# Block attention on one Trainium2 core: queries and keys as three bfloat16 parts, all nine part products in one 128-row product per head

## The chip, the cores and the metric

The kernel runs on one core of one Trainium2 chip. The metric is the device time of one execution in microseconds (us). The engines are named as the profile names them: PE is TensorE, PEld its weight loads, DVE is VectorE, ACT is ScalarE, POOL is GpSimd, SP is SyncE. PE, ACT and the others run at the same time, each in its own order, and wait for one another by semaphores.

## What is computed

Input x has 4 batches of 512 positions of 256 numbers, float32. Four blocks follow one another, each with a layer norm ahead and a residual add behind: latent attention, a mixture of experts, block attention, and the same mixture of experts again. The change touches the block attention alone:

```python
def _L0_attn_b_ref(hidden_states, Wq, Wk, Wv, Wo, Wg1, Wg2, o_norm_weight):
    N_HEADS = 32; HEAD_DIM = 8; CHUNK = 32; TOPK = 4        # S = 512, NC = 16 chunks
    q, k = _rope(q), _rope(k)                               # q, k, v = x @ W.T, [B, S, 32, 8]
    kmean = k.reshape(B, NC, C, H, D).mean(axis=2)
    gate = jnp.einsum('bshd,bnhd->bhsn', q, kmean)          # future: -1e30, own chunk: +1e30
    _, topk_idx = jax.lax.top_k(gate, TOPK)
    ...
    scores = jnp.einsum('bshd,bthd->bhst', q, k) * scale
    scores = jnp.where(allowed, scores, NEG)                # chosen chunks and causal
    p = jax.nn.softmax(scores, axis=-1)
    o = jnp.einsum('bhst,bthd->bshd', p, v)
    ...                                                     # rms norm per head, gate, @ Wo.T
```

## The kernel before, in words

`block_attention()` starts with a stage that loads and turns weights, normalizes batch 0 and fills constants (lines 1200 to 1293). One barrier ends it. Then every engine runs its own version of the same list of parts: `opening`, `round_of(b)` in a loop, `closing`. A part has 48 steps (STEPS) and deals with half of the heads (16) of one batch. In a part up to three jobs run interleaved: the heads of this half are scored (`score`), the queries and keys of the next half are made (`make`), and the half before is finished (`finish`). The first part only makes (378 to 426 us of the trace); eight parts score (426 to about 1001 us), seven of which also make; the last two only finish. Which step a piece of work stands at is a table of numbers, lines 1310 to 1348: START = [0, 10, 20, 31] is the step at which each of the four tiles of 128 positions of the next half begins, and the other numbers are steps counted from there (ROWS, KK, KQ, SPLIT, PROT, PCOPY, CHO) or from the start of the part (OG, RECIP, PROOT, XADD).

**Making.** For a tile, PE projects (L1440), DVE multiplies with the rotation table (L1747 to L1749), POOL adds the two halves into `rot` (L1929). `split` on DVE writes of each number the float32r rounding (L1761) and the remainder (L1764) into `rows`; POOL copies them within `rows` (L1937 to L1940) so that one query row of 64 numbers holds, against one key row of 64, high times high, high times low, low times high and low times low of 8 numbers each, then 4 numbers for the row maximum (MROW) and 16 for the choice of chunks (SROW: the query's mark times the key's chunk, one-hot, L1930). `turn_rows` turns `rows` on PE: eight heads a time, in four products with 128 columns each, two heads side by side (L1477); f = 0 and 1 are keys, f = 2 and 3 queries. ACT takes each out of PSUM: keys by two operations on 64 partitions each (`keep_keys`, L1657), since in `KT` each head has 128 rows of which 64 stay zero; queries by one (`keep_queries`, L1663). All four use one PSUM bank, T1, so each turning waits until ACT has emptied it.

**Scoring.** A pair of heads takes six steps. `first_pass` (L1494, mask L1496) computes scores for the row maximum, which DVE takes (`maximum`, L1822), two PSUM banks by turns. `split_maximum` (L1833, L1834) splits it, `turn_maximum` (L1506) turns it and ACT (`keep_maximum`, L1678) writes it as four rows into `QT`. Ten steps behind, `second_pass` (L1525, mask L1529) computes the scores again, turned, with the maximum subtracted within the product, and ACT takes the exponential (L1693), two banks by turns. `values` (L1546) multiplies with the values. All score products are float32r with 128 rows.

**Finishing.** DVE normalizes, POOL takes roots (L1949, four operations at the steps PROOT, 2.9 us each), DVE multiplies at the steps OG, PE turns and projects, DVE adds to x. DVE's reciprocals for the gate stand at RECIP.

## Time and profile before

| what | value |
|---|---|
| median of 3 runs | 1202.43 us (1196.23 to 1203.11) |
| the profiled execution's own time | 1205.18 us |
| its span in the profile | 1203.4 us |
| busy over the span: PE, PEld | 952.6 us (79%), 676.3 us (56%) |
| busy over the span: DVE, ACT, POOL | 804.8 us (67%), 600.6 us (50%), 407.9 us (34%) |
| block attention, entry stage | from 344.1 to 377.8 us |
| block attention, first part (makes only) | 378 to 426 us |
| block attention, the eight scoring parts | 426 to 1001 us |

A span is the time from the first instruction to the last. An engine's busy time is the time in which one of its instructions runs; PE's instructions overlap in its pipeline, so the starts of its instructions tell more than their durations. The granted clock (PEclk) is given as a share of 2.4 GHz. The rest of the span, latent attention, the experts and the output, runs code that the change doesn't touch.

### The profile page before, as it was taken

How to read it: one execution, taken by the hardware profiler on the slowest of the kernel's cores; microseconds unless marked ns; L12 is line 12 of the kernel's file. 1: busy time of each engine (PE TensorE's matmuls, PEld its weight loads, DVE VectorE, ACT ScalarE, POOL GpSimd, SP SyncE). 2: the span in 40 equal slices, each digit the busy share in tenths (PEclk: the TensorE clock that was granted, in tenths of full speed). 3: DMA queues.
4: the chain of work that ended last, by engine and by line, in shares of the span. 5: the costliest groups of instructions: out<-in, count | busy, mean ns of one | idle time of the engine just before them, and what ended most of it. 6: DMA issues, size and time to landing. Idle time of an engine off the chain costs nothing. (4 is left out here: it accounts for less than half of the span.)

```text
span 1203.4 us, 21454 instructions
## 1 busy us (share of the span) xinstructions
PE 952.6 (79%) x6296; PEld 676.3 (56%) x6296; DVE 804.8 (67%) x3761; ACT 600.6 (50%) x1267; POOL 407.9 (34%) x512
## 2 busy tenths in 40 slices
PE   3478895699413689999999989999999994698970
PEld 2356564488311456666666656666666662557860
DVE  2989967343455658879787786987969772563342
ACT  2354552178302336666656655666666662125760
POOL 1444424352650211133250422513325034136144
PEclk9788988799755579999999999999999997589995
DMA  7900000539520000000000000000000000516854
GB/s 251 278 1 1 2 1 27 179 120 308 159 68 1 1 1 1 1 1 2 2 1 2 2 4 1 2 2 1 2 1 2 1 1 1 158 46 236 298 180 134
DMA packets 70650, 74.55 MB, mean 62 GB/s; under 512 B 6905, under 2 KB 66434, under 8 KB 70530
## 3 DMA queue, kind: packets, MB, share of 16 engines
q1 hardware_dynamic: 64386, 56.33, 14.5%
q0 software_dynamic: 6144, 16.79, 4.4%
q8 instruction: 55, 0.90, 0.3%
q14 instruction: 65, 0.53, 0.1%
HBM read 38.23 MB, written 34.87 MB: 61 GB/s over the span
## 5 line engine op out<-in xcount | busy, mean ns | idle before, releaser
L1822 DVE TENSOR_REDUCE b_negmax<-b_bank 128x1 f32<-128x384 f32 (+3 forms) x384 | 225.6, 590 | 95.3 <-PE b_bank L1496 93.9
L1693 ACT ACTIVATE b_PT<-b_bank 128x512 f32<-128x512 f32 x320 | 190.7, 598 | 156.6 <-PE b_bank L1529 152.9
L1494 PE MATMUL b_bank<-b_KT,b_QT 128*128 128x128 f32 (+3 forms) x512 | 189.3, 414 | 17.6 <-DVE b_negmax L1822 12.9
L1525 PE MATMUL b_bank<-b_QT,b_KT 128*128 128x512 f32 (+3 forms) x512 | 153.1, 360 | 0.3 <-ACT b_PT L1693 0.3
L1494 PEld LDWEIGHTS b_bank<-b_KT,b_QT 128*128 128x128 f32 x512 | 91.0, 196 | 81.6 <-DVE b_negmax L1822 44.7
L1929 POOL TENSOR_TENSOR b_rot<-b_rotA,b_rotB 128x256 f32<-128x256 f32 x32 | 23.3, 730 | 319.1 <-DVE b_rotB L1749 319.1
L507 DVE COPY f_w_now<-f_w 128x512 f32 x124 | 54.2, 437 | 86.0 <-PE a_bank L355 38.2
L1477 PE MATMUL b_bank<-b_identr,b_rows 128*128 128x128 f32 x512 | 94.2, 309 | 14.4 <-ACT b_QT L1663 7.6
L1949 POOL TENSOR_TENSOR b_rms<-b_ms,minus_half 128x16 f32<-128x16 f32 x32 | 92.2, 2902 | 21.5 <-DVE b_ms L1877 21.5
L1496 PE MATMUL b_bank<-b_identb,b_tri 128*128 128x128 bf16 (+1 forms) x384 | 96.5, 251 | 0.0
L1477 PEld LDWEIGHTS b_bank<-b_identr,b_rows 128*128 128x128 f32 x512 | 74.8, 206 | 32.6 <-issue 11.1
L1440 PE MATMUL b_bank<-b_WT,hT 128*128 128x512 f32 x128 | 79.0, 707 | 15.8 <-PEq L89 15.8
L1546 PE MATMUL b_bank<-b_PT,b_VA 128*32 128x512 f32 (+3 forms) x1024 | 88.4, 441 | 0.0
L1657 ACT ACTIVATE b_KT<-b_bank 64x512 fp32r<-64x512 f32 x128 | 75.4, 589 | 25.9 <-PE b_bank L1477 25.2
L547 POOL DMA_INDIRECT sorted_x<-f_h,f_index x64 | 64.0, 1000 | 69.6 <-DVE f_index L484 51.0
L1525 PEld LDWEIGHTS b_bank<-b_QT,b_KT 128*128 128x128 f32 x512 | 86.4, 199 | 1.0 <-ACT b_PT L1693 0.5
L1529 PE MATMUL b_bank<-b_tri,b_identb 128*128 128x256 bf16 (+1 forms) x320 | 84.5, 264 | 0.0
L1496 PEld LDWEIGHTS b_bank<-b_identb,b_tri 128*128 128x128 bf16 x384 | 37.3, 97 | 45.9 <-issue 28.1
L1807 DVE MATCH_REPLACE8 b_mk<-b_find,b_gm 128x16 f32<-128x16 f32 x384 | 56.3, 159 | 0.0
L1663 ACT ACTIVATE b_QT<-b_bank 128x512 fp32r<-128x512 f32 x64 | 38.4, 599 | 35.2 <-PE b_bank L1477 34.2
L558 POOL DMA_INDIRECT f_h<-sorted_y,f_index x32 | 31.6, 987 | 65.7 <-DMA sorted_y<-f_xs 56.6
L914 DVE MATCH_REPLACE8 f_xs<-a_find,f_xs 128x64 f32<-128x64 f32 x256 | 49.9, 210 | 0.0
(274 smaller groups left out, 2101.7 us busy)
## 6 DMA issues: line engine op xcount, KB each, us to landing
f_xs<-sorted_x SPq DMA_DIRECT2D x28, 512.0 KB, 7.3
sorted_y<-f_xs SPq DMA_DIRECT2D x28, 512.0 KB, 7.7
sorted_x<-zeros SPq DMA_DIRECT2D x14, 512.0 KB, 6.0
f_w<-in_L_ffn_Wrt_up_dram SPq DMA_DIRECT2D x32, 128.0 KB, 2.8
f_w<-in_L_ffn_Wrt_down_dram SPq DMA_DIRECT2D x32, 128.0 KB, 2.8
x<-ttn_a_hidden_states_dram SPq DMA_DIRECT2D x4, 512.0 KB, 6.0
out_dram<-x SPq DMA_DIRECT2D x4, 512.0 KB, 4.6
f_xs<-sorted_x SPq DMA_DIRECT2D x4, 384.0 KB, 9.3
```

Source lines behind the costliest of these rows:

```text
L547: pool.indirect_dma_start(sorted_x[u][:, :], bass.IndirectOffsetOnAxis(ap=self.index[:, u, s, i:i + 1], axis=0), self.hs[:, u * self.HALF ...
L1440: mm = pe.matmul(T0, hT[:, c, i * P:(i + 1) * P], WT[:, c, other, :, :].rearrange("p n o -> p (n o)"), start=(c == 0), stop=(c == DC - 1))
L1477: mm = pe.matmul(T1[:, k * P:(k + 1) * P], rows[:, hd:hd + 2, :].rearrange("p h r -> p (h r)"), identr[:, :], start=True, stop=True)
L1494: pe.matmul(o[:, k, :], QT[:, p, i * P:wd], KT[:, 2 * p + a, 0:wd], start=(k == 0), stop=True, skip_group_check=True)
L1496: pe.matmul(o[:, :, P * i:wd], tri[:, :], identb[:, None, :].broadcast_to([P, len(heads), P]), start=False, stop=True, skip_group_check=Tr ...
L1525: pe.matmul(o, K[:, 2 * q + a, j * P:(j + 1) * P], Q[:, q, j * P:T], start=(len(at) == 1), stop=True, skip_group_check=True)
L1529: pe.matmul(o, identb[:, :], tri[:, None, :].broadcast_to([P, len(at), P]), start=False, stop=True, skip_group_check=True).then_inc(s_s2, 1)
L1546: mm = pe.matmul(V0[32 * s:32 * s + 32, j * P:T], VA[:, j, hd * NV:hd * NV + 32], PT[:, r0[s // 2] + s % 2, AT[j]:AT[j] + T - P * j], star ...
L1657: cp = act.activation(KTn[r, 8 * f + a:8 * f + 7 + a:2, i * P:(i + 1) * P], T1[r, :].rearrange("p (k t) -> p k t", k=4), ACT.Copy)
L1693: act.activation(PT[:, r0:r0 + len(heads), c0:c0 + wd], bank[:, sbank[(N2 * p + n) % 2], 0:wd * len(heads)].rearrange("p (h w) -> p h w", ...
L1822: dve.tensor_reduce(negmax[:, p % 2, i, heads[0]:heads[0] + len(heads)], bank[:, rbank[n % 2], 0:wd * len(heads)].rearrange("p (h w) -> p ...
L1949: pool.tensor_tensor(rms[:, k * HH:(k + 1) * HH], ms[:, k * HH:(k + 1) * HH], minus_half[:, 0:1].broadcast_to([P, HH]), ALU.pow).then_inc( ...
```

## The change

Every query and key number becomes a sum of three bfloat16 numbers (high, mid, low) instead of two float32r ones. A head's row grows from 64 to 128 bfloat16 numbers: three blocks of 32, of which 24 are used (nine part products of 8 numbers), then the 4 numbers for the maximum and the 16 for the choice. One head fills the 128 rows alone, so `QT` has a plane for each head instead of one for each pair, and `KT` needs no zero halves.

- `split` (DVE): four operations on 128x256, each waiting for the one before by a link (cast, subtract, cast, subtract), into new tiles `third` and `rest`. It no longer writes to `rows` and no longer waits for PE's turning of the tile before.
- POOL: one copy of 1152 numbers (keys, after which `s_ck` is signalled) and three of 384 (queries, then `s_cp`), instead of four of 128; the wait for PE's turning of the tile before (`s_tq`) stands here now. PE's first turning waits for `s_ck`, the third for `s_cp`.
- PE: `turn_rows` does eight bfloat16 transposes where there were four float32r products; `turn_maximum` does four bfloat16 products; the products of both passes are bfloat16, as many and as wide as before.
- ACT: `keep_keys` one operation with 1024 numbers (was two with 512), `keep_queries` one with 1024 (was 512), `keep_maximum` 1024 (was 512).
- `choose` (DVE) gets waits for `s_tq`.
- Entry stage: the three fills of zero halves and ones in `KT` (L1271 on POOL, L1282 and L1287 on DVE) and the cast of the identity go; POOL fills `rows` (128x4096 bfloat16, was 128x1024 float32).
- Steps: OG [32, 34] becomes [37, 39], RECIP's first 37 becomes 40, PROOT [20, 25, 27, 29] becomes [19, 22, 28, 33].

```diff
-            QTs = sb(ctx, "b_QT", [P, 2, NPR, T], F32R)
-            KTs = sb(ctx, "b_KT", [P, 2, HH, T], F32R)
+            QTs = sb(ctx, "b_QT", [P, 2, HH, T], BF16)
+            KTs = sb(ctx, "b_KT", [P, 2, HH, T], BF16)
...
-            rows = sb(ctx, "b_rows", [P, 2 * HH, HR], F32R)
+            rows = sb(ctx, "b_rows", [P, 2 * HH, P], BF16)
+            third = sb(ctx, "b_third", [P, 2 * HH, BLK], BF16)
+            rest = sb(ctx, "b_rest", [P, 2 * HH, HDB])
...
-                    pool.memset(KTs[HR:P, :, 0:HH:2, :].bitcast(F32), 0.0).then_inc(s_g3, 1)
+                    pool.memset(rows[:, :, :], 0.0).then_inc(s_g3, 1)
...
-                    dve.memset(KTs[0:HR, :, 1:HH:2, :].bitcast(F32), 0.0)
                     dve.memset(find[:, :, :], NONE)
                     dve.memset(kmean[:, :, :], 0.0)
-                    dve.tensor_copy(identr[:, :], ident[:, :])
-                    dve.wait_ge(s_g3, 1)
-                    dve.memset(KTs[HR + MROW:HR + MROW + 2, :, 0:HH:2, :].bitcast(F32), 1.0)
...
+            turned = T1.bitcast(BF16)
...
-            OG = [32, 34]
-            RECIP = [37, 43, 45, 46]
+            OG = [37, 39]
+            RECIP = [40, 43, 45, 46]
...
-            PROOT = [20, 25, 27, 29]
+            PROOT = [19, 22, 28, 33]
...
-                        pe.wait_ge(s_cp, t + 1)
+                        pe.wait_ge(s_ck, t + 1)
...
-                    for k in range(4):
-                        hd = 8 * f + 2 * k
-                        mm = pe.matmul(T1[:, k * P:(k + 1) * P],
-                                       rows[:, hd:hd + 2, :].rearrange("p h r -> p (h r)"), identr[:, :],
-                                       start=True, stop=True)
+                    for k in range(8):
+                        mm = pe.transpose(turned[:, k * P:(k + 1) * P], rows[:, 8 * f + k, :], identb[:, :])
...
-                        pe.matmul(o[:, k, :], QT[:, p, i * P:wd], KT[:, 2 * p + a, 0:wd], start=(k == 0), stop=True,
+                        pe.matmul(o[:, k, :], QT[:, 2 * p + a, i * P:wd], KT[:, 2 * p + a, 0:wd], start=(k == 0), stop=True,
...
-                    for a in range(2):
-                        r = slice(HR * a, HR * (a + 1))
-                        cp = act.activation(KTn[r, 8 * f + a:8 * f + 7 + a:2, i * P:(i + 1) * P],
-                                            T1[r, :].rearrange("p (k t) -> p k t", k=4), ACT.Copy)
-                    cp.then_inc(s_tk, 1)
+                    act.activation(KTn[:, 8 * f:8 * f + 8, i * P:(i + 1) * P],
+                                   turned.rearrange("p (k t) -> p k t", k=8), ACT.Copy).then_inc(s_tk, 1)
...
-                    act.activation(QTn[:, 4 * f:4 * f + 4, i * P:(i + 1) * P],
-                                   T1.rearrange("p (k t) -> p k t", k=4), ACT.Copy).then_inc(s_tqs, 1)
+                    act.activation(QTn[:, 8 * f:8 * f + 8, i * P:(i + 1) * P],
+                                   turned.rearrange("p (k t) -> p k t", k=8), ACT.Copy).then_inc(s_tqs, 1)
...
+                    r, q = slice(MROW, SROW), 2 * (p % NPR)
+                    act.activation((QT if p >= 0 else QTn)[r, q:q + 2, :], o[r, None, :].broadcast_to([4, 2, T]),
+                                   ACT.Copy).then_inc(s_mts, 1)
...
+                        dve.wait_ge(s_cp, t)
+                    hi, mid, lo = (third[:, :, HDB * k:HDB * (k + 1)] for k in range(3))
+                    link(dve.tensor_copy(hi, rot[:, :, :]))
+                    link(dve.tensor_tensor(rest[:, :, :], rot[:, :, :], hi, ALU.subtract))
+                    link(dve.tensor_copy(mid, rest[:, :, :]))
+                    dve.tensor_tensor(lo, rest[:, :, :], mid, ALU.subtract).then_inc(s_lo, 1)
...
+                        if above(t):
+                            pool.wait_ge(s_tq, t * 4)
                         pool.tensor_tensor(tock[:, :], unit[:, :], unit[:, :], ALU.mult)
...
+                        pool.tensor_copy(rows[:, 0:HH, 0:MROW].rearrange("p h (k r) -> p h k r", k=3)[:, :, :, 0:3 * HDB],
+                                         third[:, HH:2 * HH, None, 0:3 * HDB].broadcast_to([P, HH, 3, 3 * HDB])).then_inc(s_ck, 1)
+                        for k in range(3):
+                            cp = pool.tensor_copy(rows[:, HH:2 * HH, BLK * k:BLK * k + 3 * HDB].rearrange("p h (j e) -> p h j e", j=3),
+                                                  third[:, 0:HH, None, HDB * k:HDB * (k + 1)].broadcast_to([P, HH, 3, HDB]))
+                        cp.then_inc(s_cp, 1)
```

**DVE, the split of the tile that begins at step 0 of a scoring part, before** (`b_negmax` is the row maximum, `b_mrow` its split form; a wait is named by its semaphore, `b_dve` is a link to DVE's own last instruction):

```order
L1822 TENSOR_REDUCE b_negmax<-b_bank 128x1 [waits b_s1] x2
L1761 CAST b_rows<-b_rot 128x16x8 [waits b_tq,b_rot]
L1761 CAST b_rows<-b_rot 128x16x8 [waits b_tq]
L1764 TENSOR_TENSOR b_rows<-b_rot,b_rows 128x16x8 [waits b_dve]
L1764 TENSOR_TENSOR b_rows<-b_rot,b_rows 128x16x8
L1822 TENSOR_REDUCE b_negmax<-b_bank 128x1 [waits b_s1]
L1833 CAST b_mrow<-b_negmax 128x4x2 [waits b_mx]
L1834 TENSOR_TENSOR b_mrow<-b_negmax,b_mrow 128x4x2 [waits b_dve]
```

**The same place after:**

```order
L1814 TENSOR_REDUCE b_negmax<-b_bank 128x1 [waits b_s1] x2
L1752 CAST b_third<-b_rot 128x32x8 [waits b_cp,b_rot]
L1753 TENSOR_TENSOR b_rest<-b_rot,b_third 128x256 [waits b_dve]
L1754 CAST b_third<-b_rest 128x32x8 [waits b_dve]
L1755 TENSOR_TENSOR b_third<-b_rest,b_third 128x32x8 [waits b_dve]
L1814 TENSOR_REDUCE b_negmax<-b_bank 128x1 [waits b_s1]
L1825 CAST b_mrow<-b_negmax 128x4x2 [waits b_mx]
L1826 TENSOR_TENSOR b_mrow<-b_negmax,b_mrow 128x4x2 [waits b_dve]
```

The split is four instructions as before, each twice as wide, with three links where there was one; its waits for PE's turning (`b_tq`) give way to one for POOL's copies of the tile before (`b_cp`). The maximum's split stands right behind, as before.

**POOL, two tiles of a part that also finishes, before** (`b_rms` are the roots, `b_tock` a small filler ahead of the copies, `b_sig` the gate):

```order
L1929 TENSOR_TENSOR b_rot<-b_rotA,b_rotB 128x256 [waits b_qt,b_tq,b_lo,b_rp]
L1930 CAST b_rows<-b_onehot 128x16x16
L1935 TENSOR_TENSOR b_tock<-b_unit 128x1 [waits b_lo]
L1937 COPY b_rows<-b_rows 128x16x8
L1938 COPY b_rows<-b_rows 128x16x8
L1939 COPY b_rows<-b_rows 128x16x8
L1940 COPY b_rows<-b_rows 128x16x8
L1919 TENSOR_TENSOR b_sig<-b_sig,b_unit 128x128 [waits b_ga]
L1949 TENSOR_TENSOR b_rms<-b_ms,minus_half 128x16 x3
L1929 TENSOR_TENSOR b_rot<-b_rotA,b_rotB 128x256 [waits b_qt,b_tq,b_lo,b_rp]
```

**The same place after:**

```order
L1921 TENSOR_TENSOR b_rot<-b_rotA,b_rotB 128x256 [waits b_qt,b_tq,b_lo,b_rp]
L1922 CAST b_rows<-b_onehot 128x16x16
L1945 TENSOR_TENSOR b_rms<-b_ms,minus_half 128x16
L1930 TENSOR_TENSOR b_tock<-b_unit 128x1 [waits b_tq,b_lo]
L1931 COPY b_rows<-b_third 128x16x3x24
L1934 COPY b_rows<-b_third 128x16x24 x3
L1911 TENSOR_TENSOR b_sig<-b_sig,b_unit 128x128 [waits b_ga]
L1945 TENSOR_TENSOR b_rms<-b_ms,minus_half 128x16
L1921 TENSOR_TENSOR b_rot<-b_rotA,b_rotB 128x256 [waits b_qt,b_tq,b_lo,b_rp]
L1922 CAST b_rows<-b_onehot 128x16x16
```

One root now stands between the rotation's add and the copies of a tile, ahead of them, and one behind; the copies are four as before, of 1152 and three times 384 numbers, and wait for `b_tq` too.

**PE, around the first turning of a tile while a pair is scored, before** (`b_mx` is DVE's maximum, `b_mr` its split form, `b_tqs` ACT's copy of the queries before):

```order
L1506 MATMUL b_bank<-b_identr,b_mrow 128x128 [waits b_mr]
L1506 MATMUL b_bank<-b_identr,b_mrow 128x128 x3
L1494 MATMUL b_bank<-b_KT,b_QT 128x384 [waits b_mx]
L1496 MATMUL b_bank<-b_identb,b_tri 128x128
L1477 MATMUL b_bank<-b_identr,b_rows 128x128 [waits b_tqs,b_cp]
L1477 MATMUL b_bank<-b_identr,b_rows 128x128 x3
L1494 MATMUL b_bank<-b_KT,b_QT 128x384 [waits b_mx]
```

**The same place after:**

```order
L1501 MATMUL b_bank<-b_identb,b_mrow 128x128 [waits b_mr]
L1501 MATMUL b_bank<-b_identb,b_mrow 128x128 x3
L1489 MATMUL b_bank<-b_KT,b_QT 128x384 [waits b_mx]
L1491 MATMUL b_bank<-b_identb,b_tri 128x128
L1474 MATMUL b_bank<-b_identb,b_rows 128x128 [waits b_tqs,b_ck]
L1474 MATMUL b_bank<-b_identb,b_rows 128x128 x7
L1489 MATMUL b_bank<-b_KT,b_QT 128x384 [waits b_mx]
```

The products stand where they stood; the turning is eight instead of four and waits for `b_ck`, POOL's first copy, instead of `b_cp`.

## Rows read from the trace of the kernel before

**Rows 1.** Windows of the opening part and the scoring parts: busy us (count), PEclk, DMA share, GB/s
```profile
378.00:426.00 48.00, 32.97 (x99) 20.68 (x99) 23.57 (x196) 17.30 (x34) 10.22 (x32) 0.57 0.00 1
426.00:1001.00 575.00, 545.79 (x3894) 364.08 (x3894) 457.77 (x2076) 356.28 (x658) 165.28 (x262) 0.98 0.01 1
```

**Rows 2.** Waits from 426 to 1001 us: who waited for whom, us in total, times, longest
```profile
ACT b_PT L1693 <- PE b_bank L1529: 152.7, 195, 3.4
DVE b_negmax L1822 <- PE b_bank L1496: 93.9, 101, 4.6
...
PEld b_bank L1494 <- DVE b_negmax L1822: 44.7, 93, 1.1
...
DVE b_rows L1761 <- PE b_bank L1477: 12.0, 12, 1.5
...
PEld b_bank L1477 <- ACT b_QT L1663: 7.5, 14, 0.8
```

**Rows 3.** Timeline of the stage's entry: start us, us, engine, line, what [idle before]
```profile
347.62 9.05 DVE L151 TENSOR_SCALAR h<-x,ln_mv,ln_rstd 128x256 f32<-128x256 f32 x4 [1.50 <-POOL ln_rstd L161]
347.64 6.92 POOL L1271 MEMSET b_KT<- 64x8192 f32 x1
...
358.32 6.88 DVE L1282 MEMSET b_KT<- 64x8192 f32 x1 [1.65 <-issue]
...
362.76 0.57 ACT L1243 ACTIVATE b_WT<-b_bank 128x512 f32<-128x512 f32 x1
...
367.45 6.88 DVE L1287 MEMSET b_KT<- 2x8192 f32 x1 [1.75 <-issue]
...
376.14 0.11 DVE L1291 MEMSET b_VA<- 128x64 f32 x1
...
377.79 3.75 PE L1440 MATMUL b_bank<-b_WT,hT 128*128 128x512 f32 x4 [15.76 <-PEq L89]
```

**Rows 4.** Timeline of PE alone, 949.8 to 951.7 us, steady scoring
```profile
949.85 0.48 PE L1525 MATMUL b_bank<-b_QT,b_KT 128*128 128x512 f32 x1
...
950.20 0.48 PE L1494 MATMUL b_bank<-b_KT,b_QT 128*128 128x256 f32 x2
...
950.56 0.64 PE L1506 MATMUL b_bank<-b_identr,b_mrow 128*128 128x128 f32 x4
951.04 0.45 PE L1525 MATMUL b_bank<-b_QT,b_KT 128*128 128x384 f32 x2
...
951.37 0.42 PE L1494 MATMUL b_bank<-b_KT,b_QT 128*128 128x384 f32 x1
...
951.67 0.48 PE L1525 MATMUL b_bank<-b_QT,b_KT 128*128 128x256 f32 x2
```

**Rows 5.** Timeline of PE at 182 us: nine bfloat16 products, 720 columns together
```profile
182.37 0.22 PE L302 MATMUL a_bank<-f_chosen,f_before 128*128 128x144 bf16 x1 [1.36 <-DVE f_chosen L462]
182.43 0.43 PE L305 MATMUL a_bank<-f_chosen,f_ones 128*128 128x128 bf16 x8
```

**Rows 6.** Groups by line and form: count | busy us, mean ns | idle before
```profile
L1678 ACT ACTIVATE b_QT<-b_bank 4x512 fp32r<-4x512 f32 x64 | 37.8, 591 | 5.4 <-PE b_bank L1506 3.9
...
L807 ACT ACTIVATE f_xs<-f_xs 128x1024 f32<-128x1024 f32 x16 | 16.9, 1058 | 20.3 <-POOL f_xs L997 20.3
...
L1764 DVE TENSOR_TENSOR b_rows<-b_rot,b_rows 128x128 fp32r<-128x128 f32 x64 | 15.8, 289 | 1.1
...
L1761 DVE CAST b_rows<-b_rot 128x128 fp32r<-128x128 f32 x64 | 13.7, 234 | 17.4 <-PE b_bank L1477 13.8 <-POOL b_rot L1929 3.3
...
L1930 POOL CAST b_rows<-b_onehot 128x256 fp32r<-128x256 f32 x32 | 15.5, 485 | 0.0
...
L1937 POOL CAST b_rows<-b_rows 128x128 fp32r<-128x128 f32 x32 | 9.3, 289 | 0.0
```

**Rows 7.** Timeline of DVE and POOL at 597.6 us
```profile
597.62 1.04 POOL L1944 TENSOR_TENSOR b_sq<-b_O 128x512 f32<-128x512 f32 x1
597.72 0.97 DVE L1833 CAST b_mrow<-b_negmax 128x8 fp32r<-128x8 f32 x1
```

54 lines of the change are left out of this document (20 added, 34 removed), and 2 rows, old and new, of the table sems.

## The prediction, made before the changed kernel had run

> **What bounds the kernel now.** I read the windows first, to see which stretch the change touches and how full it is. The change lives in block attention: an entry stage up to 377.8 us, a part that only makes queries and keys (378 to 426), and eight scoring parts (426 to 1001). In the scoring parts PE is busy 546 of 575 us at a granted clock of 0.98 of 2.4 GHz, DVE 458, ACT 356, POOL 165 [rows 1]. PE's busy time counts its pipeline, so I then read the waits. DVE waits 94 us for PE's scores (101 times of 384) and another 12 us at L1761 for PE's turning, ACT waits 153 us for PE, and PE's next score product waits 45 us for DVE's maximum [rows 2]. So the pace passes between PE and DVE: more often DVE waits for PE, but DVE alone would need 458 of the 575 us. PE made faster can take away DVE's waits, 94 + 12 = 106 us, and no more.
>
> Third, the timeline of the entry. DVE fills `KT` with zeros and ones by two operations of 6.88 us, POOL by one of 6.92 us. DVE's last small fill ends at 376.25, ACT's last operation already at 362.76 + 0.57 = 363.33, and PE starts its first projection at 377.79 [rows 3]. DVE ends the stage.
>
> **The change part by part.** The sum is made against the profiled execution's own time, 1205.2 us, of which 1203.4 us are its span; it is 0.23% above the median of the runs, 1202.4.
>
> *Entry.* Both DVE fills go, with the idle 1.65 and 1.75 us ahead of them [rows 3]: DVE would end about 17 us sooner. DVE's first `h` operation started at 347.62, and the four took 9.05 us because the first stood until POOL's fill of 6.92 us was over [rows 3]. POOL now fills 4096 numbers in the place of 8192: half, 3.5 us. That moves `h` and what PE and ACT do behind it earlier, by 3.4 us at most; the weights' loads may hold PE, so I count 1 for it. What is late next is ACT, at 363.3 less 1 = 362.3. The 1.5 us from the end of the stage to PE's start stay (376.25 to 377.79), so PE would start at 363.8. 377.8 - 363.8 = 14.0; with all 3.4 us of `h` it would be 16.4, with none 13. I take **-14.5**.
>
> *Opening part.* One tile follows the other as a chain at half clock (0.57) [rows 1]. In the chain of a tile stand the split, POOL's copies, two turnings of keys with ACT's copies, projection and rotation. POOL: 128 numbers take 0.29 us, 256 take 0.485 [rows 6], 1.53 ns for each more, so the first copy of 1152 takes 0.29 + 1024 x 1.53 = 1.86 us; at the rate of POOL's fill (6.92 us for 8192, [rows 3]) it would be 1.0. Four copies took 1.2 us; now keys wait 1.86, +0.7. The query copies, three of 0.68 us, are needed two turnings later and lie beside them. ACT: an operation with 512 numbers takes 0.59 us (the maximum's copy), one with 1024 took 1.06 [rows 6], so two of 0.59 become one of 1.06: -0.12 each, twice. Queries +0.47 each, of which only the last tile's two are on the path. Four tiles times (0.7 - 0.24) plus 0.9: **+2.5**, between 0 and +8.
>
> *PE in the scoring parts.* From start to start in steady running: 512 columns and their mask of 128 take 0.35 us (949.85 to 950.20), two of 256 and a mask of 256 0.36, 384 + 128 and a mask of 256 0.33, 384 and a mask of 128 0.30, four turnings of the maximum with 128 columns 0.48 [rows 4]. The bfloat16 products of the router are the nearest rows of what comes: the first ended at 182.59, the last at 182.86, with 576 columns between, each with a weight load of its own: 0.47 ns a column, 0.06 us for 128 [rows 5]. A column per cycle at 2.4 GHz would be 0.42 ns. At 0.47 the first kind takes 0.30, the second 0.36, the third 0.36 (no gain), the fourth 0.24, the turning 0.24. A pair has four, two, two and two of these, one turning and one group of 2 x 128 with 256 mask columns (0.24 now; before it I count it as 0.32, twice the turning's 0.12 a product and a mask): 4 x 0.05 + 2 x 0.06 + 0.24 + 0.08 = 0.64 us; at 0.42 ns it is 0.95. Over 64 pairs 41 to 61 us; I take 50. Row turning: 8 x 0.06 = 0.48 against 4 x 0.12 = 0.48, nothing, if a transpose runs as these products do. PE gives up 50 us; it pays where DVE waits for PE. DVE still needs its 458 us, and the two take turns in being late, so I count two thirds: **-34**, between -10 and -61.
>
> *DVE's split.* Before: casts of 0.23 and subtractions of 0.29 on 128 numbers, two each, 1.05 us [rows 6]. After: the same four with 256 numbers: at least 1.05, at most 2.1; I take 1.5, since the fixed part is not doubled, and 0.05 for the added links. +0.5 over 28 tiles is +14, of which I count **+10**, as DVE does still wait at times. The wait at L1761, 12 us [rows 2], goes; what is late next is the same reduction that waits for PE, so **-7**. The turning's wait now stands on POOL, whose copies come four steps (6 us: 575 / 384 = 1.5 us a step) ahead of the first turning: 1.9 us of copy fit. Behind the waiting copy on POOL are the gate's add, the roots and the next rotation, nothing that is due within two steps.
>
> *ACT.* Keys -0.12 x 2, queries +0.47 x 2 for a tile, the maximum +0.47 for each of 64 pairs: +50 us in all (28 tiles x 0.7 = 20, 64 x 0.47 = 30), 356 becomes 406 of about 550. ACT waits 153 us for PE, which hides most of it. Where it does not: PE's fourth turning waits for ACT to empty T1 after the third; it already waits there, 7.5 us in 14 times [rows 2]. Each gets up to 0.47 longer: 28 x 0.47 = 13. I take **+6**. The maximum's copy stands two steps (3 us) ahead of its reader and is hidden by that.
>
> *POOL against DVE.* At 597.62 POOL began an operation of 1.04 us, and a cast of 8 numbers on DVE that began 0.1 later took 0.97 us [rows 7], where a cast of 128 takes 0.23 [rows 6]: it stood until POOL was done, as `h` did in the entry. POOL's copies grow from 1.2 to 1.86 + 3 x 0.68 = 3.9 us a tile, and the tile that begins at step 0 has the maximum's cast and subtraction one step behind the split. I count 0.7 us in seven parts, **+5**. The steps OG, RECIP and PROOT move by up to five steps within a part and cost nothing, since PE reads the result at step 41, two steps behind.
>
> On the last item the Trainium skill, page "SBUF — State Buffer", section "SBUF: two separate sides", goes further: the shared ports are an exclusive lock, held for a whole instruction, and a DVE operation with two SBUF inputs takes it too. By that rule the subtractions and the products at OG would stand as well, and the item would be about twice as large, the sum 5 us more; the casts agree with the rule, and no row here shows the two-input case.
>
> Sum: 1205.2 - 14.5 + 2.5 - 34 + 10 - 7 + 6 + 5 = 1173.2, against the median 0.23% less: **1170 us**.
>
> **The rivals.**
> 1. *PE's saving pays in full.* For it: DVE waits 106 us for PE. Against: in 93 places PE waits for DVE. -61 in the place of -34, and ACT's 6 hidden: 1137; half way there 1150 is already likely.
> 2. *DVE is the bound and PE's saving is worth little.* Only -10 of the 34: 1194. For it: DVE's load rises to about 480 us while PE's falls.
> 3. *Transposes don't run at 0.06 us.* Then eight take twice the time of four: 0.48 us more in each of 4 x 28 turnings, 54 us of PE, two thirds on the path: +36, 1206. Nothing in the trace shows a bfloat16 transpose. Against: the bfloat16 products with weights of their own run at 0.06 each [rows 5], and a transpose has the same 128 columns.
> 4. *The slower side: POOL holds DVE.* POOL's copies cover 3.9 us of a tile's 20 us. If in each of 28 tiles two DVE operations that read SBUF fall into them and wait 1 us each, DVE loses 56 us in the place of 5, and it is then the engine that sets the pace: 1170 + 51 = 1221. It decides from 0.8 us a tile and operation on. Against: most DVE operations behind a split read PSUM, and the split stands in three of four tiles several steps away from the maximum's cast.
> 5. *The clock falls.* PE's work shrinks by 50 of 546 us and more of it is turning. With the opening's 0.57 [rows 1] in the place of 0.98, PE's columns would take 1.7 times as long, far more than 100 us: above 1290. Against: PE's waits stay short and scattered, as the 0.98 beside 29 us of idle time shows.
>
> The Trainium skill, page "TensorE: Matmul & The Clock Gate", section "Part 4: PE-mode transpose", says that transposes don't count as busy for the clock; by that rule the float32r turning products have helped to hold the clock up here, and their going would be rival 5; no row here shows a stretch in which transposes alone decide.
>
> **How the numbers follow.** Forecast 0.50 (its own range 1155 to 1188), rival 1 0.17, rival 2 0.15, rival 3 0.08, rival 4 0.08, rival 5 0.02. About 1% is what a measurement of this kernel can tell from no change, that is below 1190.4 or above 1214.5. Faster: 0.48 of the forecast, 0.17, and 0.10 of rivals 2 and 3, 0.75. Slower: rivals 4 and 5, 0.10. The same: 0.15. The range takes rival 1 from 1140 on and rivals 2 and 3 up to 1203.
>
> **What would show it.** PE's first projection would start at 363 to 364 us; if it doesn't, the entry term is wrong. Score groups of 512 columns with a mask of 128 should stand 0.30 apart or less, and eight transposes 0.5 us; 0.9 is rival 3. The windows of the scoring parts should show some 554 us, DVE about 480 busy, and DVE's wait for scores down from 94 to about 60; near 94 with PE's wait for DVE unchanged would refute the PE term. DVE casts and subtractions of 0.5 us and more beside POOL's copies are rival 4. I am wrong in the main if the scoring parts take 575 us or more.

## The result and the profile after

The changed kernel takes 1193.07 us in the median of 10 runs (1192.06 to 1195.27), the one before on the same chip 1201.73 (10 runs, 1195.20 to 1204.05): ratio 0.9943, interval 0.9922 to 0.9963. It is 8.7 us faster where 32 were forecast. The profiled execution has a span of 1191.3 us, 12.1 less than before.

Windows of the changed kernel: entry stage, opening part, scoring parts.

```profile
core 0: us, PE busy (x) PEld busy (x) DVE busy (x) ACT busy (x) POOL busy (x), PEclk, DMA share, GB/s
342.00:359.30 17.30, 6.52 (x30) 5.00 (x30) 8.78 (x19) 3.94 (x8) 7.62 (x20) 0.60 0.24 64
359.30:406.00 46.70, 27.54 (x162) 15.93 (x162) 25.38 (x196) 19.36 (x26) 16.21 (x32) 0.72 0.01 1
406.00:983.00 577.00, 491.37 (x4257) 290.50 (x4321) 475.11 (x2070) 388.88 (x597) 207.27 (x262) 0.96 0.01 2
```

Against [rows 1], the scoring parts take 577 us where they took 575, although PE is busy 54 us less in them. DVE is busy 17 us more, ACT 33, POOL 42, and the granted clock is 0.96 where it was 0.98. Everything gained was gained ahead of them. Timeline of the entry after:

```profile
345.53 4.93 DVE L151 TENSOR_SCALAR h<-x,ln_mv,ln_rstd 128x256 f32<-128x256 f32 x4 [1.50 <-POOL ln_rstd L161]
345.55 3.51 POOL L1272 MEMSET b_rows<- 128x4096 bf16 x1
...
352.59 0.11 DVE L1287 MEMSET b_VA<- 128x64 f32 x1
...
357.27 0.57 ACT L1244 ACTIVATE b_WT<-b_bank 128x512 f32<-128x512 f32 x1
...
359.34 2.05 PE L1437 MATMUL b_bank<-b_WT,hT 128*128 128x512 f32 x2 [2.80 <-PEq L89]
```

Against [rows 3], `h` waits 3.5 us for POOL's fill where it waited 6.9, DVE ends at 352.7 and is no longer last, ACT ends at 357.84, and PE starts at 359.34 (before: 377.79). Waits of the changed kernel from 406 to 983 us:

```profile
ACT b_PT L1686 <- PE b_bank L1524: 129.7, 156, 4.0
DVE b_negmax L1814 <- PE b_bank L1491: 89.2, 82, 5.0
PEld b_bank L1489 <- DVE b_negmax L1814: 85.3, 115, 2.5
PE b_bank L1489 <- DVE b_negmax L1814: 42.2, 45, 2.2
...
PEld b_bank L1474 <- ACT b_QT L1655: 23.8, 24, 1.7
...
PE b_bank L1474 <- ACT b_QT L1655: 19.5, 22, 1.6
```

Against [rows 2], DVE waits nearly as long for scores (94 before), PE's products wait 85 us for DVE's maxima where they waited 45, and the turnings wait for ACT 24 us where they waited 7.5. The same products in the timeline of PE after, at 688 to 690 us, and the new operations by form (440 to 960 us; count, busy us, mean ns, idle before):

```profile
688.23 0.22 PE L1491 MATMUL b_bank<-b_identb,b_tri 128*128 128x128 bf16 x1
688.28 0.61 PE L1474 MATMUL b_bank<-b_identb,b_rows 128*128 128x128 bf16 x8
688.73 0.61 PE L1550 MATMUL b_bank<-ident,b_OT 128*128 128x128 f32 x4
...
690.44 0.39 PE L1489 MATMUL b_bank<-b_KT,b_QT 128*128 128x512 bf16 x1 [0.56 <-DVE b_negmax L1814]
690.66 0.22 PE L1491 MATMUL b_bank<-b_identb,b_tri 128*128 128x128 bf16 x1
690.72 0.38 PE L1520 MATMUL b_bank<-b_QT,b_KT 128*128 128x384 bf16 x2
```

```profile
L1655 ACT ACTIVATE b_QT<-b_bank 128x1024 bf16<-128x1024 bf16 x54 | 55.4, 1026 | 22.4 <-PE b_bank L1474 22.1
L1670 ACT ACTIVATE b_QT<-b_bank 4x1024 bf16<-4x1024 f32 x57 | 58.0, 1017 | 1.4
L1755 DVE TENSOR_TENSOR b_third<-b_rest,b_third 128x256 bf16<-128x256 f32 x26 | 11.1, 426 | 0.9
L1752 DVE CAST b_third<-b_rot 128x256 bf16<-128x256 f32 x26 | 7.4, 283 | 0.0
L1931 POOL COPY b_rows<-b_third 128x1152 bf16<-128x1152 bf16 x26 | 29.8, 1145 | 0.0
L1934 POOL COPY b_rows<-b_third 128x384 bf16<-128x384 bf16 x78 | 39.9, 552 | 0.0
```

Eight transposes take 0.45 us from their first start to the next product (688.28 to 688.73), and 512 columns with a mask of 128 take 0.28 (690.44 to 690.72). So PE did get as fast as the quicker of the two rates in the prediction, at which its count gives 61 us and not the 50 that it took. Where they went is what the experiments ask.

### The profile page after: what moved, and what is told of

It is laid out like the page before. It is cut to its first block and busy times, and to the rows that moved or that the text cites. A ratio compares the mean times of both kernels' runs of the same rounds, so it can differ in the third digit from the quotient of the medians.

```text
span 1191.3 us, 22455 instructions
## 1 busy us (share of the span) xinstructions
PE 897.5 (75%) x6745; PEld 601.9 (51%) x6808; DVE 807.9 (68%) x3758; ACT 639.2 (54%) x1203; POOL 451.6 (38%) x512
## 5 line engine op out<-in xcount | busy, mean ns | idle before, releaser
L1489 PE MATMUL b_bank<-b_KT,b_QT 128*128 128x128 bf16 (+3 forms) x453 | 115.0, 302 | 45.8 <-DVE b_negmax L1814 42.2
L1520 PE MATMUL b_bank<-b_QT,b_KT 128*128 128x128 bf16 (+2 forms) x508 | 123.7, 306 | 1.1 <-ACT b_PT L1686 0.5
L1489 PEld LDWEIGHTS b_bank<-b_KT,b_QT 128*128 128x128 bf16 x512 | 44.4, 101 | 127.9 <-DVE b_negmax L1814 85.3
L1474 PE MATMUL b_bank<-b_identb,b_rows 128*128 128x128 bf16 x1024 | 84.6, 230 | 32.0 <-ACT b_QT L1655 21.7
L1945 POOL TENSOR_TENSOR b_rms<-b_ms,minus_half 128x16 f32<-128x16 f32 x32 | 92.8, 2906 | 18.1 <-DVE b_ms L1869 18.1
L1474 PEld LDWEIGHTS b_bank<-b_identb,b_rows 128*128 128x128 bf16 x1024 | 67.0, 103 | 60.1 <-ACT b_QT L1655 26.9
L1655 ACT ACTIVATE b_QT<-b_bank 128x1024 bf16<-128x1024 bf16 x64 | 65.7, 1026 | 29.4 <-PE b_bank L1474 29.2
L1437 PE MATMUL b_bank<-b_WT,hT 128*128 128x512 f32 x128 | 75.5, 676 | 3.5 <-PEq L89 2.8
L1650 ACT ACTIVATE b_KT<-b_bank 128x1024 bf16<-128x1024 bf16 x64 | 65.3, 1021 | 22.9 <-PE b_bank L1474 22.3
L1670 ACT ACTIVATE b_QT<-b_bank 4x1024 bf16<-4x1024 f32 x64 | 65.1, 1017 | 6.1 <-PE b_bank L1501 4.6
L1520 PEld LDWEIGHTS b_bank<-b_QT,b_KT 128*128 128x128 bf16 x512 | 43.0, 100 | 23.4 <-issue 2.1
```

Of the source, the lines that this page charges most:

```text
L1437: mm = pe.matmul(T0, hT[:, c, i * P:(i + 1) * P], WT[:, c, other, :, :].rearrange("p n o -> p (n o)"), start=(c == 0), stop=(c == DC - 1))
L1474: mm = pe.transpose(turned[:, k * P:(k + 1) * P], rows[:, 8 * f + k, :], identb[:, :])
L1489: pe.matmul(o[:, k, :], QT[:, 2 * p + a, i * P:wd], KT[:, 2 * p + a, 0:wd], start=(k == 0), stop=True, skip_group_check=True)
L1520: pe.matmul(o, K[:, 2 * q + a, j * P:(j + 1) * P], Q[:, 2 * q + a, j * P:T], start=(len(at) == 1), stop=True, skip_group_check=True)
L1655: act.activation(QTn[:, 8 * f:8 * f + 8, i * P:(i + 1) * P], turned.rearrange("p (k t) -> p k t", k=8), ACT.Copy).then_inc(s_tqs, 1)
L1945: pool.tensor_tensor(rms[:, k * HH:(k + 1) * HH], ms[:, k * HH:(k + 1) * HH], minus_half[:, 0:1].broadcast_to([P, HH]), ALU.pow).then_inc( ...
```

## The experiments

Two measures serve all of them. DVE makes 48 row maxima in each of eight parts, one a step: the *first maximum* dates the end of the opening part, and the *stretch* is from the first of the 384 to the last. And where TensorE's granted clock fell to 0.50, I add (1 - granted clock) x length over windows of 0.5 us, from the first maximum to the last: the full-speed time *lost*, and the number of separate *drops*. Both measures are of one profiled execution of each kernel (that of b_steps was 5.8 us above its median, that of e_fills 4.9 below), so a difference of a few us between two stretches, or two lost times, is not safe by itself.

| kernel | median us | ratio to before (interval) | first max. | stretch | lost, drops |
|---|---|---|---|---|---|
| before (profiled) | 1205.2 | 1 | 426.9 | 567.1 | 12.3, 5 |
| after | 1193.07 | 0.9943 (0.9922 to 0.9963) | 406.8 | 573.7 | 24.8, 12 |
| e_narrow | 1148.29 | 0.9566 (0.9536 to 0.9596) | 415.9 | 522.3 | 6.2, 4 |
| e_fills | 1203.22 | 1.0008 (0.9992 to 1.0024) | 415.3 | 570.7 | 18.1, 9 |
| e_third_pool | 1199.20 | 0.9975 (0.9954 to 0.9995) | 411.7 | 575.8 | 23.1, 12 |
| e_steps | 1178.63 | 0.9806 (0.9779 to 0.9833) | 408.0 | 560.6 | 14.5, 7 |
| s_two | 1170.25 | 0.9731 (0.9699 to 0.9763) | 408.2 | 551.2 | 9.6, 6 |
| s_pool | 1173.28 | 0.9761 (0.9728 to 0.9794) | 405.2 | 552.6 | 11.2, 5 |
| s_queries | 1172.80 | 0.9748 (0.9710 to 0.9786) | 405.9 | 554.2 | 6.4, 3 |
| s_max | 1175.77 | 0.9777 (0.9744 to 0.9810) | 408.3 | 556.9 | 9.4, 3 |
| s_all | 1146.86 | 0.9550 (0.9521 to 0.9580) | 404.4 | 532.9 | 6.7, 3 |
| b_steps | 1218.45 | 1.0144 (1.0109 to 1.0180) | 425.6 | 585.7 | 25.8, 9 |
| s_act | 1183.08 | 0.9838 (0.9807 to 0.9870) | 408.2 | 563.7 | 16.3, 7 |
| s_spread | 1190.56 | 0.9916 (0.9884 to 0.9948) | 406.6 | 572.1 | 16.2, 6 |
| w_after | 1192.98 | 0.9951 (0.9933 to 0.9969) | 406.2 | 573.7 | 21.4, 10 |
| w_after3 | 1188.46 | 0.9910 (0.9882 to 0.9937) | 408.7 | 569.7 | 14.5, 7 |
| w_before | 1213.30 | 1.0129 (1.0098 to 1.0160) | 424.0 | 579.3 | 17.4, 9 |
| w_steps | 1179.31 | 0.9839 (0.9813 to 0.9866) | 407.2 | 560.0 | 11.2, 4 |
| w42_after | 1190.10 | 0.9891 (0.9871 to 0.9910) | 408.3 | 572.6 | 17.9, 8 |
| w42_after3 | 1185.14 | 0.9855 (0.9832 to 0.9877) | 408.2 | 565.6 | 7.7, 3 |

Each ratio is against runs of the kernel before on the same chip, the rest is from the profiled execution. My first theory (A) was that DVE sets the pace in most steps, so that PE's saving had been worth nothing from the start.

**e_narrow: PE's speed alone.** On the kernel before:

```diff
-QTs = sb(ctx, "b_QT", [P, 2, NPR, T], F32R)
+QTs = sb(ctx, "b_QT", [P, 2, NPR, T], BF16)
```

and the same for `KTs`, `rows`, `identr` and `mrow` (so the fills of `KTs` in the entry stage shorten too). 

> The kernel before with bfloat16 in the place of float32r in the queries, keys, rows, row maxima and the identity, and nothing else: the score products lose the bits that float32r held, so this run is for its time alone. It gives TensorE the speed of the change (55 ns for 128 columns) without the third part, the new copies, or the moved steps. Theory A (VectorE sets the pace of most steps of a scoring part, where its wait for a maximum is 0 before and after): the scoring parts, 72 to 76 us each before, lose at most 2 us each, the wait of PE for VectorE grows by the 50 us that its products shorten, and what the kernel gains is 5 to 15 us, part of it in the entry stage, whose fills of the keys are half as long. Rival B, the prediction's term (two thirds of PE's saving is paid): scoring parts 4 to 5 us shorter each, some 34 us in all, and the kernel is 1160 to 1170. If B holds, the saving is there in the change too and something the change added takes it back.

Measured: 1148.3 us, 54 less than before, stretch 522.3 against 567.1. Windows of this kernel, then its waits from 416 to 944 us:

```profile
416.00:944.00 528.00, 453.97 (x3826) 258.77 (x3886) 454.48 (x2076) 352.10 (x657) 165.39 (x262) 0.99 0.01 2
```

```profile
PEld b_bank L1494 <- DVE b_negmax L1822: 81.2, 118, 1.7
DVE b_negmax L1822 <- PE b_bank L1496: 53.5, 54, 3.3
```

DVE's work is what it was (454 against 458), and its wait for scores fell from 94 to 53.5: PE's speed is paid with 44.8 us of stretch. Theory A fell, and something that the change added takes a saving back. But 44.8 us is not yet the change's own saving. With rows of 64 numbers a turning of e_narrow is four bfloat16 products and takes half the time of the change's eight (0.22 us here, 468.12 to 468.34, against 0.45):

```profile
468.12 0.39 PE L1477 MATMUL b_bank<-b_identr,b_rows 128*128 128x128 bf16 x4
468.34 0.61 PE L1555 MATMUL b_bank<-ident,b_OT 128*128 128x128 f32 x4
```

Over 28 tiles of four turnings that is some 25 us of PE time that e_narrow saves and the change does not. What the change's saving is worth comes out with s_all below.

**e_steps and b_steps: the moved rows of the step table.** e_steps is the changed kernel with

```diff
-OG = [37, 39]
-RECIP = [40, 43, 45, 46]
-PROOT = [19, 22, 28, 33]
+OG = [32, 34]
+RECIP = [37, 43, 45, 46]
+PROOT = [20, 25, 27, 29]
```

and b_steps the kernel before with the reverse. 

> The changed kernel with the three rows of the table of steps as before (the multiplication of the output, the reciprocals and the roots). Theory A (the moves shift VectorE's work between steps at which it sets the pace anyway): within 4 us of the changed kernel either way. Rival E (the moves themselves cost what step 39 and step 40 gained in length, 0.6 and 0.9 us for each part, against 0.65 at step 32): 2 to 6 us faster. The other side (the moves keep the output's work away from the steps where queries are turned, 34 and 35): 3 to 8 us slower.

> The kernel before with the three rows of the step table as the change has them (OG 37, 39; RECIP 40; PROOT 19, 22, 28, 33), and nothing else. In the change, taking the three rows back to the old ones shortened the kernel by 14.5 us. Theory J (the old steps 32 and 34 of OG lie in a hole, where VectorE would otherwise wait for TensorE behind the turning, while 39 and 40 are steps that VectorE fills anyway; the hole is there before the change too, 0.4 and 0.5 us of waits at steps 33 and 35): 7 to 14 us slower than before. Rival K (the hole only opened with ScalarE's longer copies, so the moves cost only together with them): within 4 us of before.

Measured: taking the rows back makes the change 14.4 us faster (1178.6), and moving them in the kernel before costs 15.9 (1218.5). The moves cost by themselves; this is more than any side of the first expectation allowed, and just above J's 7 to 14. I read off the mean lengths of DVE's steps in parts 1 to 6 of the changed kernel, against those of e_steps: steps 32 to 35 together 6.90 us against 7.03, 37 to 40 7.51 against 6.05, 44 and 45 2.46 against 2.04. So 1.35 us of products (OG) left the first group and freed 0.13, and lengthened the second, in which the first reciprocal stands in both tables, by 1.46. The first group had a hole: DVE is idle in steps 32 to 35 for 2.18 us a part in the changed kernel and for 0.87 in e_steps; b_steps and before have 2.13 and 0.98. In the kernel before the same moves make 1.32 us of the two groups together (9 us in seven parts), and steps 44 and 45 another 1.47 (3.67 against 2.20, 10 us), where DVE waits for PE behind the drops of the clock described below; no run there separates the two. The changed kernel, part 3, PE's timeline:

```profile
680.67 0.38 PE L1520 MATMUL b_bank<-b_QT,b_KT 128*128 128x512 bf16 x1
680.88 0.22 PE L1524 MATMUL b_bank<-b_tri,b_identb 128*128 128x128 bf16 x1
681.68 0.62 PE L1474 MATMUL b_bank<-b_identb,b_rows 128*128 128x128 bf16 x8 [0.57 <-ACT b_QT L1655]
682.23 1.07 PE L1541 MATMUL b_bank<-b_PT,b_VA 128*32 128x384 f32 x16
683.23 0.39 PE L1489 MATMUL b_bank<-b_KT,b_QT 128*128 128x512 bf16 x1
```

The last turning waits until ACT has emptied the bank (a copy of 1.02 us), a microsecond of values follows, and only then the scores of step 35, at 683.23: DVE waits 1.68 us for them with nothing to do. In the old table OG lay in that hole. In the new one it stands at 39, and behind it:

```profile
692.48 0.38 PE L1520 MATMUL b_bank<-b_QT,b_KT 128*128 128x512 bf16 x1
692.69 0.22 PE L1524 MATMUL b_bank<-b_tri,b_identb 128*128 128x128 bf16 x1
695.09 0.49 PE L1489 MATMUL b_bank<-b_KT,b_QT 128*128 128x256 bf16 x2 [2.18 <-DVE b_negmax L1814]
695.37 0.42 PE L1491 MATMUL b_bank<-b_identb,b_tri 128*128 128x256 bf16 x1
```

PE waits 2.18 us for the maximum that stands behind DVE's work of steps 39 and 40 (that of step 41, for which the product of step 43 waits), whose last part is a reciprocal of 0.94 us. Windows of the changed kernel there:

```profile
691.00:693.00 2.00, 1.83 (x20) 1.21 (x17) 1.96 (x14) 1.75 (x3) 0.00 (x0) 1.00 0.00 0
693.00:695.00 2.00, 0.00 (x0) 0.00 (x0) 1.97 (x5) 0.74 (x2) 0.00 (x0) 1.00 0.04 8
695.00:697.00 2.00, 1.91 (x12) 1.17 (x13) 1.93 (x23) 0.11 (x1) 0.00 (x0) 0.56 0.00 0
697.00:699.00 2.00, 1.91 (x17) 1.27 (x19) 1.87 (x8) 1.95 (x3) 0.00 (x0) 0.58 0.00 0
```

PE stands for two microseconds, and then its granted clock is 0.50, or 1.2 GHz, for 3.4 us (a mean of 0.56 and 0.58 in these windows). The same wait of 2.17 or 2.18 us stands in each of parts 0 to 6, and such a drop follows it in four of them, parts 1, 3, 5 and 6, at step 41 or 42. In e_steps the wait there is 1.08 to 1.09 us in parts 1 to 6 (1.37 in part 0) and no drop follows; b_steps has the same (idle 2.23 us in part 3, and then 0.53).

**Four cuts of what the change added, on e_steps.** From e_narrow to e_steps the stretch grows by 38.3 us. The kernels leave out, in turn: s_two the last subtraction of the split, so that the third part is zero; s_pool POOL's copies for 8 heads of 16; s_queries ACT's copy of 4 query heads of 8, the others zero; s_max the row maxima of every second head; s_all all of these.

```diff
 s_two
-link(dve.tensor_copy(mid, rest[:, :, :]))
-dve.tensor_tensor(lo, rest[:, :, :], mid, ALU.subtract).then_inc(s_lo, 1)
+dve.tensor_copy(mid, rest[:, :, :]).then_inc(s_lo, 1)
 s_pool
-pool.tensor_copy(rows[:, 0:HH, 0:MROW]...
+pool.tensor_copy(rows[:, 0:HH // 2, 0:MROW]...
 s_queries
-act.activation(QTn[:, 8 * f:8 * f + 8, ...
+act.activation(QTn[:, 8 * f:8 * f + 4, ...
 s_max
-act.activation((QT if p >= 0 else QTn)[r, q:q + 2, :], o[r, None, :].broadcast_to([4, 2, T]), ...
+act.activation((QT if p >= 0 else QTn)[r, q, :], o[r, :], ...
```

> The changed kernel with the old steps (OG, RECIP, PROOT), and without the third part: the last subtraction of the split is left out, and the third part stays the zeros of a fill in the entry stage. VectorE's split then takes 1.0 us, as before the change; all else is as it was. From the run with bfloat16 in the place of float32r alone to the one with the old steps, the stretch from the first row maximum to the last grew from 522.3 to 560.6 us, 38.3. Theory F (VectorE's own time, 0.43 us for each of 28 tiles, is paid one for one, since it stands at steps where VectorE doesn't wait): 9 to 13 us of the 38 go. Rival G (the end of the split is on the chain to GpSimd's copies and the turning): more than 13, since the keys come sooner too. Rival H (ScalarE's copies hold the turnings, and VectorE's split is hidden): 0 to 4.

> The changed kernel with the old steps, and GpSimd's four copies for 8 heads of 16 (half of the rows of the queries and keys stay zero): its copies take half as long, 1.3 us a tile less. Two operations of VectorE at steps 5, 26 were 0.08 and 0.14 us longer beside GpSimd's copies, 0.23 a tile. Theory F: that is all, 28 x 0.23 = 6, so 3 to 7 us faster than with the whole copies. Rival I (the copies are late for the turnings, whose wait for them stands on TensorE): more than 8. Rival H: within 2.

> The changed kernel with the old steps, and ScalarE's copies of the turned queries for 4 heads of 8 (the other heads of the queries stay zeros of a fill in the entry stage, which lengthens that stage by a few us; the comparison goes by the stretch from the first row maximum to the last, 560.6 us with the whole copies). TensorE's fourth turning and the first waited for ScalarE's copies 22.2 + 17.9 us with the old steps, 10.0 + a few with bfloat16 alone. Theory H (the copies of 1.02 us in the place of 0.68 hold TensorE in the turnings and push the exponentials back): 10 to 20 us of the 38 go. Theory F (VectorE's load is most of it): 2 to 8 us.

> The changed kernel with the old steps, and ScalarE's copy of the turned row maxima into one head of two (512 numbers in the place of 1024, so the second head of each pair goes without its maximum): 0.43 us less of ScalarE for each of 64 pairs, 28 us. All theories: hidden, within 3 us, since nobody waits for this copy and ScalarE waits over 100 us for TensorE. If it is worth more than 5, ScalarE's load as such is a bound, and the prediction's reason for hiding it is wrong.

> The changed kernel with the old steps and all four cuts together: no third part (VectorE 0.43 us a tile less), GpSimd's copies for half the heads, ScalarE's query copies for four heads of eight, the maximum's copy into one head. Apart they took 9.4, 8.0, 6.4 and 3.7 us off the stretch from the first row maximum to the last, 27.5 of the 38.3 us by which it is longer than with bfloat16 alone. Theory F (each engine's added work is paid by itself at steps of its own): 530 to 536 us of stretch, 1146 to 1152 in all. Rival L (they share a chain, and together they are worth less than apart): above 540. Rival M (something else in the change, such as more TensorE instructions in the turning, holds the rest): the 10 us left stay and the stretch is not under 530.

Measured on the stretch: 9.4, 8.0, 6.4 and 3.7 us, and all four 27.7, the sum of the four (27.5). The median of s_all is 1146.9, 31.8 below e_steps. Only s_two is clear of e_steps by its interval alone; the other three are a step of 3 to 6 us each, and it is their sum that is shown. So the gains of the engines add up: theory F, and no shared chain (L). How much of each is the engine's own time and how much the clock is not separated: the lost time falls too, from 14.5 us to between 6.4 and 11.2 in the four and to 6.7 in s_all. The expectation of s_pool counted 6 us of DVE's operations beside POOL; 8.0 came. The total of 532.9 stays 10.6 above e_narrow, and it still has the eight products of a turning, rival M's own example. They are 25 us more of PE time than e_narrow's four, which could make the 10.6, but no run takes them out alone.

s_all is also the nearest there is to the change's PE saving by itself. Its operations are about as long as those of the kernel before: split 1.00 us (before 1.02), query copies 0.60 (0.60), the maximum's copy 0.59 (0.59), one key copy of 1.02 for two of 0.59; only POOL's copies are longer, 1.70 us (1.17). Its turnings are the change's. The two stretches, before and then s_all:

```profile
427.00:994.00 567.00, 538.22 (x3850) 358.34 (x3852) 454.69 (x2067) 350.66 (x649) 165.28 (x262) 0.98 0.01 1
408.00:938.00 530.00, 473.47 (x4298) 279.13 (x4296) 456.20 (x2039) 339.22 (x595) 180.05 (x262) 0.99 0.01 2
```

PE is busy 65 us less, DVE as long as before, and the stretch is 34.2 us shorter (567.1 to 532.9). The maximum's copy, which I had called hidden, is worth 3 to 4 us.

**e_third_pool and s_act: DVE's load onto other engines.** The same output; POOL makes the last subtraction, or ACT the first cast.

```diff
 e_third_pool, on the changed kernel
-dve.tensor_tensor(lo, rest[:, :, :], mid, ALU.subtract).then_inc(s_lo, 1)
+pool.tensor_tensor(third[:, :, 2 * HDB:3 * HDB], rest[:, :, :], third[:, :, HDB:2 * HDB],
+                   ALU.subtract).then_inc(s_l3, 1)
 s_act, on e_steps
-link(dve.tensor_copy(hi, rot[:, :, :]))
+act.activation(third[:, :, 0:HDB], rot[:, :, :], ACT.Copy).then_inc(s_l3, 1)
```

> The changed kernel with the last operation of the split (the third part, rest less middle) on GpSimd ahead of its copies in place of VectorE: VectorE loses 0.43 us for each of 32 tiles, 14 us in all, GpSimd gains some 0.6 to 0.8 us for each. Theory A (VectorE sets the pace in most steps): 7 to 14 us faster than the changed kernel, scoring parts 1 to 1.5 us shorter each. Rival C (ScalarE's longer copies took PE's saving): within 3 us of the changed kernel. Rival D (GpSimd collides with VectorE): VectorE's own operations get longer beside the new GpSimd operation and the time is the same or up to 5 us longer.

> The changed kernel with the old steps, and the first cast of the split on ScalarE (at step 4 of a tile) in the place of VectorE; the output stays the same. VectorE loses 0.28 us and a link for each of 28 tiles, 9 us, ScalarE gains some 0.4 each. Theory F (VectorE's load at steps 4, 14, 24, 35 is paid one for one): 4 to 9 us faster than 1178.6. Rival N (the split waits for ScalarE, which stands in its exponentials: a new wait on VectorE, as GpSimd's part of the split gave one when the third operation was moved there): 0 to 8 us slower.

Measured: 6.1 us slower than the changed kernel in the medians (3.8 by the ratios), and 4.4 slower than e_steps; in both the intervals overlap, so slower is not certain, but the gains of 7 to 14 and 4 to 9 us that F would give did not come. Timeline of e_third_pool, POOL and then DVE:

```profile
638.99 0.67 POOL L1929 TENSOR_TENSOR b_third<-b_rest,b_third 128x256 bf16<-128x256 f32 x1 [1.78 <-DVE b_third L1754]
...
639.87 1.14 POOL L1933 COPY b_rows<-b_third 128x1152 bf16<-128x1152 bf16 x1
```

```profile
640.04 1.01 DVE L1824 CAST b_mrow<-b_negmax 128x8 bf16<-128x8 f32 x1
641.08 0.41 DVE L1825 TENSOR_TENSOR b_mrow<-b_negmax,b_mrow 128x8 bf16<-128x8 f32 x1
```

POOL's copy now starts as the maximum's cast is due, and the cast, 0.18 us elsewhere, stands until the copy is over. At the same step of e_steps the copy starts earlier and the cast takes 0.26. This is rival 4's mechanism, real but for one operation of a tile. In s_act the subtraction waits 5.6 us in all for ACT (7 times), PE's turnings wait 25 us for ACT's query copies where they waited 19.5, and the rest of the loss I can't place. What happened is what rivals D and N describe.

**s_spread: the turnings spread evenly.**

```diff
-ROWS = [8, 10, 13, 14]
-KQ = [14, 15]
+ROWS = [8, 10, 12, 14]
+KQ = [13, 15]
```

> The changed kernel with the old steps, and the turnings of a tile evenly spread: ROWS 8, 10, 12, 14 in the place of 8, 10, 13, 14, with ScalarE's query copies at 13 and 15 in the place of 14 and 15. TensorE's last turning then comes two steps behind the third, not one. Theory H (the wait of the last turning for ScalarE's copy of 1.02 us, 22.2 + 17.9 us in all, is paid): that wait falls by half or more, and the kernel is 4 to 10 us faster. Rival (the turning now waits for VectorE's marks of the chosen blocks, made at step 11, or TensorE's wait is hidden anyway): within 3 us, or slower.

Measured: 11.9 us slower than e_steps. The rival holds: in its waits from 408 to 979 us, the turning waits for the marks of the chosen blocks.

```profile
PE b_bank L1474 <- DVE b_rows L1803: 27.6, 21, 1.8
```

**e_fills: the two fills of the keys put back.**

```diff
+dve.memset(KTs[0:64, :, 1:HH:2, :], 0.0)
 dve.memset(find[:, :, :], NONE)
 dve.memset(kmean[:, :, :], 0.0)
+dve.memset(KTs[96:98, :, 0:HH:2, :], 1.0)
```

> The changed kernel with the two fills of the keys by VectorE put back into the entry stage (in bfloat16, so perhaps shorter than before). Theory A (the 16 us of the entry stage are the fills and the join with GpSimd's fill, and they are the whole gain): VectorE ends in the entry stage later by the two fills, at about 4 to 9 us; since VectorE ended at 352.7 and PE began at 359.3 behind ScalarE's 357.8, the first 5 to 6 us of it are free and 0 to 4 us are paid. Rival (the fills by themselves were the cost, whichever type): 10 us or more slower.

Measured: 10 us slower in the median (7.8 by the ratios), 8.5 on the first maximum; theory A's 0 to 4 us was wrong, and the rival's number is nearer. Timeline of DVE in this kernel:

```profile
350.92 3.47 DVE L1282 MEMSET b_KT<- 64x4096 uint32 x1 [0.79 <-issue]
...
356.55 6.88 DVE L1285 MEMSET b_KT<- 2x8192 bf16 x1 [1.74 <-issue]
```

The fill with zeros halved with the type, the fill with ones did not, and the idle 1.74 us ahead of it stayed.

**Unread products in PE's idle time: is it the clock?** keep_warm is k products of 512 bfloat16 columns (0.21 us each) into a bank that nobody reads at that time; the output is the same. On the changed kernel, w_after:

```diff
+if w.score and w.finish and u == 41:
+    pe.wait_ge(s_mts, first_pair + 6)
+    keep_warm(T2, 6)
 if w.score:
     first_pass(p, n)
```

w_after3 adds 3 of them at step 28 and 4 ahead of the fourth turning at step 14, w_before has w_after's on b_steps, w_steps has only those of step 14, on e_steps. 

> The changed kernel with work added: ahead of the score product of step 41, whose wait for VectorE's maximum leaves TensorE idle for some 2 us (692.9 to 695.1 in part 3), six products of 512 columns into the bank of the row maxima, which nobody reads; 1.3 us in each of seven or eight parts. In the changed kernel TensorE's granted clock fell to 0.50 for about 3.4 us in 12 places, and 4 of them begin at step 41 or 42, right behind this idle stretch (parts 1, 3, 5, 6); with the old steps none begins there. Theory C (the moved steps cost their 13 to 15 us in good part through the clock: TensorE stands, the clock falls, the products that follow take twice as long): the drops at 41 and 42 go, and the kernel is 4 to 10 us faster although it does more. Theory J alone (only VectorE's own time at steps 39 and 40 costs): the same within 3 us. If the added products stand in the way: 3 to 10 us slower.

> The changed kernel with such unread products at three places: six ahead of step 41's score product, three ahead of step 28's (drops of the clock in parts 2 and 4) and four ahead of the fourth turning at step 14 (drops in parts 0, 2 and 4), 0.21 us each. Theory C: the drops at 28 and 14 go too, 2 to 5 us faster than with step 41's alone. Theory J: no faster than the changed kernel. Where TensorE's idle time is shorter than the products, as at step 28, they may cost their 0.64 us a part, 5 us.

> The kernel before with the three rows of the step table as changed (1218.5 us, 15.9 more than before; 9 drops of the clock, 7 of them from step 41 or 47 on, 25.8 us of full-clock work lost in all against 12.3), and the six unread products ahead of step 41's score product. Theory C: the drops at 41 and 42 go, 8 to 13 us of the 15.9 come back: 1205 to 1211. Theory J: 1215 to 1222.

> The changed kernel with the old steps (1178.6 us), and four unread products of 512 columns ahead of the fourth turning at step 14, where the clock fell in parts 0, 3, 4 and 5 behind TensorE's wait for ScalarE's copy of the queries. Theory C: those drops go, 3 to 7 us faster, 1172 to 1176, and this would be the fastest kernel here that computes the reference. If the products stand in the way of the turning (0.86 us for each of eight parts): 3 to 7 us slower.

The products of step 41 missed: PE runs ahead of DVE, so they ran before the idle stretch, and the drops at 41 and 42 stayed in all four parts (10 drops in the place of 12). w_after is the same as the changed kernel, w_before inconclusive (its interval overlaps that of b_steps). w_after3, with the drops at 14 and 28 gone from part 1 on, is 4.6 us faster, and each of its runs is faster than each of w_after's on the same chip. w_steps is not faster although its lost time fell from 14.5 to 11.2: it seems that the products cost there what the clock gave. So I placed eight where the wait is, ahead of step 42:

> The changed kernel with eight unread products of 512 columns (1.7 us a part) ahead of the score product of step 42. In the run with six of them ahead of step 41 they lay in the wrong place: TensorE runs ahead of VectorE, so they began 1.2 us after VectorE's step 38 began and were over before the idle stretch, and the drops behind it stayed in parts 1, 3, 5 and 6; the stretch that leaves TensorE idle is the wait of step 42's product for the maximum of step 40. Theory C: now the drops at 41 and 42 go, and the kernel is 3 to 8 us faster than 1193. Theory J alone: 1191 to 1196, drops gone or not.

> The changed kernel with unread products at step 42 (eight), 28 (three) and 14 (four). With those of 28 and 14 and misplaced ones at 41 it was 4.5 us faster than the changed kernel (1188.5 against 1193.0), its drops of the clock down from 12 to 7. Theory C: with the drops at 42 gone too, 1181 to 1186: of the 14 us that the moved rows cost, the clock's share is then 5 or more. Theory J: 1187 to 1190, since what is left is VectorE's own time.

Windows of w42_after at the place shown above:

```profile
693.00:695.00 2.00, 1.58 (x11) 0.70 (x8) 1.97 (x5) 0.63 (x2) 0.00 (x0) 1.00 0.00 0
695.00:697.00 2.00, 1.45 (x13) 0.89 (x14) 1.93 (x23) 0.92 (x3) 0.00 (x0) 1.00 0.00 0
```

The clock stays at 1.00, and all drops at 41 and 42 are gone. The kernel is 3.0 us faster in the median (1190.1), and with all three places 7.9 (1185.1); by the ratios, each against the kernel before on its own chip, it is 6 and 11, and both intervals are clear of the changed kernel's. 15 added products a part, 3.2 us of PE's time in each, and it gets faster. DVE's steps show which part is whose: in both kernels steps 44 and 45 are back at the 2.04 us of e_steps (2.46 in the changed kernel), while steps 37 to 40 stay at 7.53. So theory C holds, but for a small part of the moved rows: 0.42 us a part, 3 us in seven parts, are the clock at step 42. Most of the rest, 1.33 us a part or 9 us, is DVE's own time, J. Of the other drops, those at 28 are in the changed kernel and not in e_steps, so they came with the moved rows too; those at 14, behind turnings that wait for ACT's longer copies, e_steps has as well, and they are part of the price of the additions.

The fastest kernel here that computes the reference is e_steps, 1178.6 us: the change without its moved rows. w_steps (1179.3) is no different from it.

## Why the prediction was wrong

In the profiled executions the 12.1 us come out as: first maximum 20.1 us earlier; PE's saving, with the change's own turnings, -34.2 on the stretch (before to s_all); the additions +27.7 (s_all to e_steps); the moved rows +13.1 (e_steps to after); the part behind the last maximum +1.4. The forecast had -12; -34 and -7 for the wait at L1761; +21 (10 + 6 + 5); 0; and 0.

- *The step that failed:* "The steps OG, RECIP and PROOT move by up to five steps within a part and cost nothing, since PE reads the result at step 41, two steps behind." It looked at the reader of the result and not at the engine that does the work. OG left a hole for steps that DVE fills, and DVE's maxima behind it came late for PE: 14.4 us in the change, 15.9 in the kernel before, for a term that stood at nothing. With the old rows the kernel takes 1178.6 us and lies in the range of 1155 to 1188.
- *PE's saving.* "I count two thirds: -34" came out: 34.2. There is some luck in it. The saving was 61 us at the measured rate and not 50, so that a little over half of it is paid; and the 34.2 hold the end of the wait at L1761, which had -7 of its own and no run. In e_narrow, whose turnings are shorter too, 44.8 are paid, and DVE's wait for scores falls from 94 to 53.5. The text's own test, "near 94 with PE's wait for DVE unchanged would refute the PE term", did not apply: DVE's wait is 89, but PE's nearly doubled. Waits that stay the same while the work shrinks say that something else has grown.
- *The additions.* Split, ACT and POOL stood at +21 and measured 27.7, with half of POOL's copies still in s_all. DVE's split was right in size (1.43 us for 1.5; the last subtraction is paid with 9.4 us for a forecast of 10). ACT's +6 was too small: half of the query copies gives 6.4, and the maximum's copy, "hidden", 3.7. ACT's 100 us and more of waits for PE were no cover, since its copies stand between PE and the next turning. POOL's +5 was too small: half of the copies gives 8.0.
- *Entry.* -14.5 forecast; from the stage's first operation to PE's start 33.7 us became 17.3, 16.4 less. That is what the prediction gave with all of the 3.4 us of `h`, of which it counted 1; ACT is last, as it said. The part ahead of the stage also ended 2 us sooner in the trace of after. The opening part, from PE's start to the first maximum, went from 49.1 us to 47.5 where +2.5 was forecast. The prediction gave PE's speed nothing there: e_narrow has 45.0, and against that the change is 2.5 slower.
- *The rivals.* Rival 2's number (1194) is nearest, but by luck: it has PE's saving worth 10 us, and s_all shows 34.2. Rival 1's -61 did not come either. Rival 3 is refuted, eight transposes take 0.45 us. Rival 4's mechanism exists. In e_steps the maximum's cast and subtraction of step 5 are 0.08 and 0.14 us longer than before; single ones take 0.75 to 0.96 us, but few, where rival 4 needed two such in each tile. Rival 5 in its whole form is refuted (0.96), but a small form of it is real: 12 drops where there were 5, and 12.5 us more of full-speed time lost.
- The scoring parts took 577 us, and "575 or more" was set beforehand as wrong in the main.

The Trainium skill, page "SBUF — State Buffer", section "SBUF: two separate sides", has a DVE operation with two SBUF inputs held too by the lock on the shared ports, if the POOL operation reads SBUF, as these copies do; the trace agrees: the maximum's subtraction, 0.18 us elsewhere, takes 0.41 beside POOL's copies (641.08 above).

## What to carry to other kernels

Before a step of a hand-written order is called free to move, look up where its engine waits in the trace: work in a hole costs nothing, and one step further on it costs its whole length. When a large saving leaves the time unchanged, measure the saving alone first; here one run with only the data type changed showed that it is paid, and that the additions had to be searched. Look then at what that run saves which the change doesn't: here it had half of the turning products. An engine that waits 100 us in all is still no cover for an operation that stands between two others: ask for each operation who waits for it.

## What was not expected of the hardware

- TensorE's clock can fall to 1.2 GHz in steady work behind a short idle stretch. PE idle for 2.17 us was followed by a drop in four parts of seven (PE idle in 692.9 to 695.1, then granted 0.56 and 0.58 in the two windows behind), idle for 1.58 us at step 15 in three of seven; each of these drops lasted 3.4 us. Unread products in the first stretch hold the clock at 1.00, and in three places a part they make the kernel 7.9 us faster.
- A fill by DVE goes by its elements on one partition, not by its partitions: ones on 2 partitions take 6.88 us for 8192 numbers in bfloat16 as in float32, zeros on 64 partitions 3.47 us once they are written two at a time (uint32), half of the 6.88 before.
- One operation of DVE on 8 numbers took 1.01 us beside a POOL copy of 1.14 us, and 0.18 without.
